# A recurrence whose step is computed wholly in fp16 passes, with the turned state in PSUM

## What was changed

The high and low parts of Wh and of h now cover all four chunks. The turned h of a step is written to PSUM: its first half into columns of `sum_ps`, its second half into columns of the bank `z` that the step has just left. `h_hi` and `h_lo` are made in two instructions each, one for a half, from PSUM. Each chain from block 3 on is 32 matmuls with the high part of h, then 16 with the low part; it waits for the halves of `h_hi`, then for those of `h_lo`. The scaled copy of Wh for the fp32 chunks is no longer made; two more chunks of high and low Wh are.

```diff
+        def h_part(t, part):
+            ps = z[t % 2] if part else sum_ps
+            return ps[:, 256:256 + PW]
...
             def h_high(n, t):
                 i = split_at(n, t)
-                act.wait_ge(h_turned, PARTS * (STEPS * n + t + 2))
-                nc.scalar.activation(h_hi[:, i % 2], h_t[:, t, NC - PC:NC], ACT.Copy, scale=2.0 ** H_UP).then_inc(h_hi_done, 1)
+                for part in range(PARTS):
+                    act.wait_ge(h_turned, PARTS * (STEPS * n + t + 1) + part + 1)
+                    nc.scalar.activation(h_hi[:, i % 2, part], h_part(t, part), ACT.Copy,
+                                         scale=2.0 ** H_UP).then_inc(h_hi_done, 1)
...
             def h_low(n, t):
                 i = split_at(n, t)
-                dve.wait_ge(h_hi_done, i + 1)
-                nc.vector.scalar_tensor_tensor(h_lo[:, i % 2], h_t[:, t, NC - PC:NC], 2.0 ** H_UP, h_hi[:, i % 2],
-                                               ALU.mult, ALU.subtract).then_inc(h_lo_done, 1)
+                for part in range(PARTS):
+                    dve.wait_ge(h_hi_done, PARTS * i + part + 1)
+                    nc.vector.scalar_tensor_tensor(h_lo[:, i % 2, part], h_part(t, part), 2.0 ** H_UP, h_hi[:, i % 2, part],
+                                                   ALU.mult, ALU.subtract).then_inc(h_lo_done, 1)
...
-                        nc.vector.transpose(h_t[:, t, PC * part:PC * part + PC].rearrange("p c b -> p (c b)"),
-                                            h_rows(t // QT)[:, row:row + PW]).then_inc(h_turned, 1)
+                        turned = h_t[:, t, PC * part:PC * part + PC].rearrange("p c b -> p (c b)")
+                        if split_at(n, t) >= 0:
+                            turned = h_part(t, part)
+                            if t == 2 and part == 0 and live(n + 2):
+                                dve.wait_ge(xtop_summed, n + 2)
+                        nc.vector.transpose(turned, h_rows(t // QT)[:, row:row + PW]).then_inc(h_turned, 1)
...
-                    for k in range(PC):
-                        step_product(z[t % 2], h_hi[:, i % 2, k], wh_hi[:, k], False)
-                        step_product(z[t % 2], h_hi[:, i % 2, k], wh_lo[:, k], False)
-                    pe.wait_ge(h_lo_done, i + 1)
-                    for k in range(PC):
-                        mm = step_product(z[t % 2], h_lo[:, i % 2, k], wh_hi[:, k], k == PC - 1)
+                    for k in range(NC):
+                        part, at = k // PC, G * (k % PC)
+                        if k % PC == 0:
+                            pe.wait_ge(h_hi_done, PARTS * i + part + 1)
+                        step_product(z[t % 2], h_hi[:, i % 2, part, at:at + G], wh_hi[:, k], False)
+                        step_product(z[t % 2], h_hi[:, i % 2, part, at:at + G], wh_lo[:, k], False)
+                    for k in range(NC):
+                        part, at = k // PC, G * (k % PC)
+                        if k % PC == 0:
+                            pe.wait_ge(h_lo_done, PARTS * i + part + 1)
+                        mm = step_product(z[t % 2], h_lo[:, i % 2, part, at:at + G], wh_hi[:, k], k == NC - 1)
```

More of the change, by code:

```diff
@@ L114, in build @@
         xw_down = sb("xw_down", [128, 2])
[L116 to L119, removed]
+        wh_hi = sb("wh_hi", [128, NC, D], F16)
+        wh_lo = sb("wh_lo", [128, NC, D], F16)
+        h_hi = sb("h_hi", [128, 2, PARTS, PW], F16)
+        h_lo = sb("h_lo", [128, 2, PARTS, PW], F16)
         z_up = sb("z_up", [128, 1])
@@ L200, in build @@
         z_up_step = sem("z_up_step")
-        wh_scaled = sem("wh_scaled")
         wh_hi_done = sem("wh_hi_done")
@@ L268, in x1_rows @@
             return cols(xs0[:, q])
-        def wh_up(k):
-            return w0_sq[:, k]
+        def h_part(t, part):
+            ps = z[t % 2] if part else sum_ps
+            return ps[:, 256:256 + PW]
         def split_at(n, t):
@@ L385, in h_high @@
                 i = split_at(n, t)
-                act.wait_ge(h_turned, PARTS * (STEPS * n + t + 2))
-                nc.scalar.activation(h_hi[:, i % 2], h_t[:, t, NC - PC:NC], ACT.Copy, scale=2.0 ** H_UP).then_inc(h_hi_done, 1)
[L389 to L394, removed]
+                for part in range(PARTS):
+                    act.wait_ge(h_turned, PARTS * (STEPS * n + t + 1) + part + 1)
+                    nc.scalar.activation(h_hi[:, i % 2, part], h_part(t, part), ACT.Copy,
+                                         scale=2.0 ** H_UP).then_inc(h_hi_done, 1)
             def high_wh(k):
                 act.wait_ge(w_up_done, 3)
-                nc.scalar.activation(wh_hi[:, k], wh_sb[:, NC - PC + k], ACT.Copy, scale=wup[:, 3:4]).then_inc(wh_hi_done, 1)
+                nc.scalar.activation(wh_hi[:, k], wh_sb[:, k], ACT.Copy, scale=wup[:, 3:4]).then_inc(wh_hi_done, 1)
             def xs_high(m, c):
@@ L436, in window @@
                         h_high(n, t)
-                    if n == PAIRED - 1 and t < PC:
-                        scaled_wh(t)
+                    if n == PAIRED - 1 and t < NC:
                         high_wh(t)
@@ L653, in low_wh @@
                 dve.wait_ge(wh_hi_done, k + 1)
-                nc.vector.scalar_tensor_tensor(wh_lo[:, k], wh_sb[:, NC - PC + k], wup[:, 3:4], wh_hi[:, k],
+                nc.vector.scalar_tensor_tensor(wh_lo[:, k], wh_sb[:, k], wup[:, 3:4], wh_hi[:, k],
                                                ALU.mult, ALU.subtract).then_inc(wh_lo_done, 1)
@@ L795, in window @@
                         z_ups()
-                    if n == PAIRED - 1 and t in (4, 5):
+                    if n == PAIRED - 1 and 4 <= t < 4 + NC:
                         low_wh(t - 4)
@@ L1027, in chain @@
             def chain(n, t):
-                if n == PAIRED and t == 0:
-                    pe.wait_ge(wh_scaled, PC)
                 pe.wait_ge(z_seeded, STEPS * n + t + 1)
@@ L1032, in chain @@
                     pe.wait_ge(wh_in, NJ * DMA)
[L1034 to L1039, removed]
+                if n < PAIRED:
+                    for k in range(NC):
+                        if k % PC == 0:
+                            pe.wait_ge(h_turned, PARTS * (STEPS * n + t) + k // PC + 1)
+                        mm = step_product(z[t % 2], h_t[:, (t - 1) % STEPS, k], wh_sb[:, k], k == NC - 1)
+                else:
                     i = split_at(n, t - 1)
                     if i == 0:
-                        pe.wait_ge(wh_lo_done, PC)
-                    pe.wait_ge(h_hi_done, i + 1)
-                    for k in range(PC):
-                        step_product(z[t % 2], h_hi[:, i % 2, k], wh_hi[:, k], False)
-                        step_product(z[t % 2], h_hi[:, i % 2, k], wh_lo[:, k], False)
-                    pe.wait_ge(h_lo_done, i + 1)
-                    for k in range(PC):
-                        mm = step_product(z[t % 2], h_lo[:, i % 2, k], wh_hi[:, k], k == PC - 1)
+                        pe.wait_ge(wh_lo_done, NC)
+                    for k in range(NC):
[4 more added lines that the diff above has]
+                        step_product(z[t % 2], h_hi[:, i % 2, part, at:at + G], wh_lo[:, k], False)
+                    for k in range(NC):
+                        part, at = k // PC, G * (k % PC)
+                        if k % PC == 0:
+                            pe.wait_ge(h_lo_done, PARTS * i + part + 1)
+                        mm = step_product(z[t % 2], h_lo[:, i % 2, part, at:at + G], wh_hi[:, k], k == NC - 1)
                 mm.then_inc(z_product, 1)
```

## The computation

```python
ys = cond * SCALE
d = rsqrt(einsum('bi,io->bo', ys * ys, w0 * w0) + 1e-8)
x = x + einsum('bsi,io->bso', x * ys[:, None, :], w0) * d[:, None, :]
xw = einsum('ntd,dh->nth', x, Wx) + b
def step(prev_h, xw_t):
    next_h = tanh(xw_t + prev_h @ Wh)
    return next_h, next_h
_, hs = scan(step, cond, swapaxes(xw, 0, 1))
out = x + swapaxes(hs, 0, 1)
```

## Baseline

| | before |
|---|---|
| time, median of 3 runs | 1225.57 us (1224.98 to 1226.51) |
| the profiled execution | 1222.69 us, span 1220.6 us |
| busy: PE, DVE, ACT, POOL | 1154.0, 1004.2, 696.8, 770.9 us |
| granted TensorE clock | 0.999 |
| `h_lo` on VectorE, 464 times | 539 ns on average |
| `h_hi` on ScalarE, 464 times | 258 ns on average |
| 16 fp32 and 24 fp16 matmuls of a step | 274 and 219 to 222 ns each, overlapping |

### Profiler output for the unedited kernel

The page is one execution under the profiler, slowest core; times in us unless marked ns, Lnnn a source line. Parts: engine busy times, 40 slices in busy tenths (PEclk is TensorE's granted clock), DMA queues, the critical chain, the costliest instruction groups (busy, mean ns, idle before and its releaser), DMA issues. The chain is left out here.

```text
span 1220.6 us, 74703 instructions
## 1 busy us (share of the span) xinstructions
PE 1154.0 (95%) x32984; PEld 770.2 (63%) x32984; DVE 1004.2 (82%) x3316; ACT 696.8 (57%) x2017; POOL 770.9 (63%) x637
## 2 busy tenths in 40 slices
PE   9999999999999999999999999999999999999986
PEld 5578766666666666666666666666666666666664
DVE  6776788888888888888888888888888888888765
ACT  2545465655655665656556656656556556565654
POOL 1776765666765666755667656667656667556641
PEclk9999999999999999999999999999999999999999
DMA  9422222222222222222222222222222222211111
GB/s 196 73 59 64 69 59 56 64 56 64 64 59 53 67 58 66 60 59 57 57 64 66 62 55 64 55 65 64 60 51 61 68 62 60 61 30 39 38 36 41
DMA packets 148947, 75.16 MB, mean 62 GB/s; under 512 B 15884, under 2 KB 147088, under 8 KB 148624
## 3 DMA queue, kind: packets, MB, share of 16 engines
q1 hardware_dynamic: 147672, 69.16, 24.4%
q10 hardware_dynamic: 952, 1.23, 0.4%
HBM read 36.77 MB, written 33.55 MB: 58 GB/s over the span
## 5 line engine op out<-in xcount | busy, mean ns | idle before, releaser
L381 ACT ACTIVATE w_sb<-z,z_down 128x64 f32<-128x64 f32 x928 | 238.7, 308 | 248.1 <-PE z L1023 245.7
L660 DVE SCALAR_TENSOR_TENSOR h_lo<-h_t,h_hi 128x64 f16<-128x64 f32 x464 | 250.1, 539 | 80.6 <-ACT h_hi L387 80.6
L737 DVE STREAM_TRANSPOSE h_t<-w_sb 128x64 f32<-128x64 f32 x1022 | 219.5, 240 | 117.7 <-ACT w_sb L381 82.0
L1023 PE MATMUL z<-w_sq,h_t 128*32 128x128 f32 x7424 | 290.1, 274 | 23.8 <-DVE h_t L737 23.1
L1023 PEld LDWEIGHTS z<-w_sq,h_t 128*32 128x32 f32 x7424 | 213.7, 110 | 134.0 <-issue 60.6
L491 POOL TENSOR_TENSOR x_t<-yd,x_t 128x512 f32<-128x512 f32 x128 | 164.4, 1285 | 167.5 <-DVE yd L694 167.4
L495 POOL TENSOR_TENSOR x_lo<-x_s,x_hi 128x512 f16<-128x512 f32 x124 | 144.3, 1164 | 178.0 <-ACT x_s L415 178.0
L515 POOL TENSOR_TENSOR o_r<-w_sb,xs 128x512 f32<-128x512 f32 x128 | 162.7, 1282 | 91.6 <-ACT w_sb L381 88.1
L953 PE MATMUL y_ps<-xs_hi,w_hi 128*32 128x512 f16 x2056 | 203.4, 379 | 0.1
L387 ACT ACTIVATE h_hi<-h_t 128x64 f16<-128x64 f32 x464 | 119.7, 258 | 146.6 <-DVE h_t L737 146.6
L953 PE MATMUL xw_ps<-x_lo,wx_hi 128*32 128x512 f16 (+2 forms) x2048 | 200.7, 372 | 0.2 <-issue 0.2
(11 more groups left out here) (105 smaller groups left out, 1650.3 us busy)
## 6 DMA issues: line engine op xcount, KB each, us to landing
out_dram<-o_r SPq DMA_DIRECT2D x508, 64.0 KB, 1.8
x_in<-in_x_dram SPq DMA_DIRECT2D x448, 64.0 KB, 2.1
x_in<-in_x_dram SPq DMA_DIRECT2D x12, 256.0 KB, 7.2
x_in<-in_x_dram SPq DMA_DIRECT2D x8, 128.0 KB, 3.6
w_sb<-in_L_cond_weight_dram ACTq DMA_DIRECT2D x4, 256.0 KB, 6.3
wx_sb<-in_L_cond_Wx_dram SPq DMA_DIRECT2D x4, 256.0 KB, 8.0
wh_sb<-in_L_cond_Wh_dram SPq DMA_DIRECT2D x4, 256.0 KB, 6.5
out_dram<-o_r SPq DMA_DIRECT2D x3, 48.0 KB
```

Source lines behind the costliest of these rows:

```text
L381: nc.scalar.activation(h_rows(t // QT)[:, row + at:row + at + PW], z[t % 2][:, at:at + PW], ACT.Tanh, scale=z_down[:, 0:1]).then_inc(h_don ...
L660: nc.vector.scalar_tensor_tensor(h_lo[:, i % 2], h_t[:, t, NC - PC:NC], 2.0 ** H_UP, h_hi[:, i % 2], ALU.mult, ALU.subtract).then_inc(h_lo ...
L737: nc.vector.transpose(h_t[:, t, PC * part:PC * part + PC].rearrange("p c b -> p (c b)"), h_rows(t // QT)[:, row:row + PW]).then_inc(h_turn ...
L1023: mm = nc.tensor.matmul(bank[G * j:G * j + G, 0:128], h, w[:, 128 * j:128 * j + 128], start=False, stop=last, skip_group_check=True)
```

## Measured

New time over old: 1.0397, so slower.

The kernel became slower: 1273.42 us (1271.56 to 1278.09, three runs) against 1225.57 us, a ratio of 1.0397 with a 95% interval of 1.0352 to 1.0442. The profiled execution has a span of 1271.3 us, at a granted clock of 0.997.

A forecast was written before the change was run, and what follows sets the result against it. In a block's second half h_lo holds the step; without that wait ScalarE becomes the limit. Five steps by 0.15 us, about 0.8 us a block, give 23 us over 29 blocks; 1225.6 - 24 is about 1201 us, range 1178 to 1224 us.

The forecast's parts named there:

- The low part of h, `h_lo`, waits for GpSimd's share of the SBUF ports; from PSUM it costs about 0.2 us: Second half of a block, VectorE: h_lo with two SBUF operands averages 0.538 us; from PSUM about 0.2 us was estimated.
- Five steps of each block by 0.15 us, 23 us in all, nothing in the first half of a block: Second half of a block: the h_lo wait goes in about five steps, 0.15 us each, 23 us over 29 blocks.
- The 0.05 us that the sum takes off for the second `h_hi`: ScalarE before tanh: its 0.20 us slack was reduced by 0.05 us for the second h_hi instruction.
- On TensorE a saving of a tenth of a microsecond at best: TensorE's chain: 16 fp32 matmuls (0.61 us) give way to 24 narrow ones, eight taking 0.29 us; at best 0.1 us saved.
- The chain now waits for the high part `h_hi`, but the side work before it covers that: Chain start: it waits only for h_hi's first half; h_hi ends at 621.03, TensorE starts at 621.01 anyway, behind its filler.
- h_lo still stalls, now twice a step, 1270 us: Rival on VectorE: h_lo stalls with one SBUF operand, 0.1 us more in each of 464 steps; slower had chance 0.14.

## Afterwards

### Why the prediction was wrong

I forecast 1201 us, 1178 to 1224 us. The measured 1273.4 us lie outside of that, and on the other side of the time before.

**The main cause.** TensorE ran short of instructions. Replacing the 16 fp32 matmuls of a step by 24 fp16 ones gave it 16 more instructions a step (a matmul and its weight load are one each), 7,424 in all, that also follow each other faster (14 ns apart in place of 27 ns). The trace after shows 199 stretches over 0.3 us, 181 us together, that end 1.2 to 1.65 us after a 16,384-byte packet of its instruction queue has landed, and 188 of 198 distances between them are multiples of 254 instructions; the trace before has 46 and 21 us. With the columns that TensorE streams and the waits for h_hi and h_lo left as in the kernel after, but each of two passes issued as 8 matmuls of 256 columns in place of 16 of 128 (which leaves out a part of the products), the kernel took 1164.9 us: 109 us came back with 32 fewer matmuls and weight loads a step, and of the distances between such stretches 5 of 58 were still multiples of 254. The other way round, about 16 more instructions a step in the side work of the kernel before raised such idle time from 21 to 69 us, but the time by 13 us only: the number of instructions alone does not set the price.

The Trainium skill, page "Runtime: NRT & Kernel Launch", section "Instruction fetch mechanics", says that an engine's instructions are refilled in blocks of 16 KiB, 256 instructions. The trace agrees (29 more packets of 16,384 bytes for 7,424 more instructions, 256 each). That section of the Trainium skill also says that the cost of crossing such a block is mostly hidden; the trace disagrees with 181 us of a span of 1271 us, and the measurement decides.

**"The low part of h, `h_lo`, waits for GpSimd's share of the SBUF ports; from PSUM it costs about 0.2 us": right.** It took 225 ns a half in the kernel after, and no more than 227 ns beside GpSimd, against 539 ns on average before. In the trace before, 366 of its 464 instances lasted over 0.3 us, and all of those ended 77 to 86 ns after the end of a GpSimd instruction. The Trainium skill, page "SBUF — State Buffer", section "SBUF: two separate sides", calls the port pair that the two engines share an exclusive lock, which a VectorE operation with two SBUF inputs needs when a GpSimd operation reads SBUF, and for which the loser blocks wholly; the 77 to 86 ns agree.

**"Five steps of each block by 0.15 us, 23 us in all, nothing in the first half of a block": too small.** With the second half of h alone kept in PSUM, and not one instruction more on TensorE, the kernel took 1175.3 us, 49 us less than the 1224.3 us of the kernel before beside it. Where the gain lies was nearly right: over 28 blocks of the traces 38 us of it in the second half of a block and 5 us in the first. So was the number of steps: five of a block gained 0.18 to 0.35 us each. The size was wrong, 0.27 us on average and not 0.15, which makes 1.35 us a block. The 0.05 us that the sum takes off for the second `h_hi` stands in no row; two halves took 0.43 us in the kernel after, from 611.93 to 612.36, where one had taken 0.26 us.

**"On TensorE a saving of a tenth of a microsecond at best": the step that failed.** I priced the new chain by the time its matmuls take on the array and did not count the instructions, so the sum holds nothing for the wait for them. TensorE's busy time did fall, from 1154.0 to 1115.3 us; its idle time rose from 66.6 to 156.0 us, and the stretches that end behind a block of instructions from 21 to 181 us. Against the kernel with the second half of h alone in PSUM, the kernel after lost 98 us.

**"The chain now waits for the high part `h_hi`, but the side work before it covers that": partly.** Waits of about 0.22 us at the head of a chain do show in the trace after. They are not what made it slow: the kernel with two passes of 256 columns keeps them, 448 waits of 0.44 us on average, and takes 1164.9 us.

**The way to the other side, "h_lo still stalls, now twice a step, 1270 us": near the measured time by luck, with the wrong cause.** No h_lo lasted over 227 ns in the whole trace after.

What stays open: why the same 260 packets leave 21, 40 and 111 us of idle time behind blocks in three kernels (the one before, that with the second half of h in PSUM, and the kernel after with its low pass at 256 columns). The count alone doesn't set it, nor does the mean pace: packets start 4.14 us apart in the kernel before with split side work, which idles 69 us behind them, and 4.29 us apart in the kernel after, with 181 us. The pace within a block may matter, as in the trace before fp32 matmuls of a chain start 27 ns apart and fp16 ones 14 ns; no run shows it. Whether the waits in the stream, or other traffic on the DMA engines, also delay a block wasn't tried. Nor do the runs with 256 columns tell a matmul from the weight load that goes with it, since both fell together.

### What to carry to other kernels

Count TensorE's instructions when a change trades few slow matmuls for many short ones: here TensorE's busy time fell by 39 us while the idle time behind blocks of instructions rose by 160 us. The sign is idle time put down to "issue" in the middle of groups that wait for nothing, at equal distances in instructions (here 254). Where that shows, try wider or fewer matmuls before cheaper ones. And take a change of two parts apart: here the second half of h in PSUM alone was 4% faster, hidden under the loss of the rest.

### What the runs showed of the hardware that I had not expected

- TensorE's instructions came in packets of 16,384 bytes on queue 8 (289 packets for 73,392 matmuls and weight loads in the kernel after), with 0.96 us (before) to 1.06 us (after) from start to landing in the median, and TensorE went on 1.2 to 1.65 us after the landing in 199 stops of the kernel after. From 130 to 1050 us, the starts of two packets were 4.58 us apart on average before and 4.29 us after; in none of the seven kernels was the 1st percentile of that distance below 3.3 us.
- A VectorE instruction with one operand in PSUM and one in SBUF kept its 225 ns beside GpSimd instructions of 1.0 to 1.3 us (552 of 928 lay wholly within one), where the same with both in SBUF took up to 970 ns.
- Idle time behind blocks partly replaces other waits: 48 us more of it, in the kernel before with its side work split into more matmuls, cost 13 us of time, while the wait for `h_lo` fell from 61 to 43 us.
